# An RWKV stage in a vision tower: channel mixing one step behind the attention half, transposes between keys and channel keys, normalisation on ScalarE

### Which function is being tuned?

```python
for l in range(L):                                   # L = 4
    h = layernorm(x, ln1_w[l], ln1_b[l])
    hh = time_shift(h)
    xk, xv, xr = (h * m[l] + hh * (1 - m[l]) for m in (tmk, tmv, tmr))
    k = xk @ Wk[l].T; v = xv @ Wv[l].T; sr = sigmoid(xr @ Wr[l].T)
    x = x + (sr * wkv(time_decay[l], time_first[l], k, v)) @ Wo[l].T
    h = layernorm(x, ln2_w[l], ln2_b[l])
    hh = time_shift(h)
    xk = h * cmk[l] + hh * (1 - cmk[l])
    xr = h * cmr[l] + hh * (1 - cmr[l])
    kf = square(relu(xk @ Wck[l].T))                 # 1024 channels
    x = x + sigmoid(xr @ Wcr[l].T) * (kf @ Wcv[l].T)
```

### What does the change do?

The channel half of chunk s (its f16 inputs, channel keys, gate, values and second residual) now runs in step s + 1, so the first step has none and the last channel half stands alone behind the last step. The mix that makes its inputs (`mix_b`) stays in step s, at the end of VectorE's step. The two normalisations move from VectorE (subtract, multiply) to ScalarE (`Identity` with scale rs and bias -mean * rs), and GpSimd computes that bias with two more small operations. TensorE runs all six keys, then t2(s), then t1(s + 2), then the channel half of s - 1. On ScalarE norm2(s) stands between the evictions of keys 1 and 2, norm1(s + 2) between those of keys 4 and 5; the exponentials of both channel blocks stand around t2, ahead of t1 and the channel keys. VectorE's step is residual1, statistics2, low_keys_input(s - 1), statistics1, exponents and scan without an interruption, mix_b, mix_a.

```diff
@@ -503,10 +505,10 @@
         sigmoid = made("sigmoid", len(GROUPS))
         gated = made("gated", len(GROUPS))
         res2 = made("res2", len(GROUPS), 2)
-        ve1 = made("ve1", 1)
-        ve2 = made("ve2", 1)
-        rs1_made = made("rs1_made", 1)
-        rs2_made = made("rs2_made", 1)
+        ve1 = made("ve1", 2)
+        ve2 = made("ve2", 2)
+        rs1_made = made("rs1_made", 2)
+        rs2_made = made("rs2_made", 2)
         def credit(eng, *sems):
...
@@ -515,7 +517,23 @@
         def has(step, k):
-            return not isinstance(step[0], int) or CHUNKS * step[0] + step[1] + k < CHUNKS * LAYERS
+            return not isinstance(step[0], int) or 0 <= CHUNKS * step[0] + step[1] + k < CHUNKS * LAYERS
+
+        def layer_of(step):
+
+            return step[0] + step[1] // CHUNKS
+
+        def out_bank(s, i):
+
+            return (3 * NT * s[1] + i) % 2
+
+        def gate_bank(s, i):
+
+            return (3 * NT * (s[1] + 1) + NT + i) % 2
+
+        def value_bank(s, i):
+
+            return (3 * NT * (s[1] + 1) + 2 * NT + i) % 2
         def tok(buf, b):
...
@@ -604,25 +622,31 @@
                 nc.gpsimd.memset(reset[:].rearrange("p (n t) -> p n t", t=TP)[:, :, 0:1], 2 * NEVER).then_inc(zeroed, 1)
                 credit(pool, ve1, ve2, rs1_made, rs2_made, sigmoid, gated, res2)
-                def root(mv, vr_, rs_, stats, ve, done, step):
+                def root(mv, vr_, rs_, nb_, stats, ve, done, step):
                     pool.wait_ge(stats.sem, stats.at(step))
                     pool.sem_inc(carrier, 1)
                     nc.gpsimd.tensor_scalar(vr_, mv[:, :, 1], 1.0, EPS, ALU.mult, ALU.add).then_inc(ve.sem, 1)
+                    nc.gpsimd.tensor_scalar(nb_, mv[:, :, 0], -1.0, 0.0, ALU.mult, ALU.add).then_inc(ve.sem, 1)
+                    pool.wait_ge(ve.sem, ve.at(step, 1))
+                    nc.gpsimd.tensor_tensor(rs_, vr_, half_neg[:, 0:NT], ALU.pow).then_inc(done.sem, 1)
+                    pool.wait_ge(done.sem, done.at(step, 1))
                     pool.wait_ge(ve.sem, ve.at(step))
-                    nc.gpsimd.tensor_tensor(rs_, vr_, half_neg[:, 0:NT], ALU.pow).then_inc(done.sem, 1)
-
-                norm1 = lambda s: root(mv1, vr[:, 0, :], rs1[:], mv1_made, ve1, rs1_made, s)
-                norm2 = lambda s: root(mv2, vr[:, 1, :], rs2[:], mv2_made, ve2, rs2_made, s)
+                    nc.gpsimd.tensor_tensor(nb_, nb_, rs_, ALU.mult).then_inc(done.sem, 1)
+
+                norm1 = lambda s: root(mv1, vr[:, 0, :], rs1[:], nb1[:], mv1_made, ve1, rs1_made, s)
+                norm2 = lambda s: root(mv2, vr[:, 1, :], rs2[:], nb2[:], mv2_made, ve2, rs2_made, s)
                 def step(s):
-                    low_pieces(s, range(2))
+                    channel = later(s, -1) if has(s, -1) else None
+                    if channel:
+                        low_pieces(channel, range(2))
                     norm2(s)
+                    if channel:
+                        low_pieces(channel, range(2, PIECES))
                     if has(s, 2):
                         norm1(later(s, 2))
-                    low_pieces(s, range(2, PIECES))
-                    if not has(s, 1):
-                        norm1(later(s, 1))
-                    residual2(s)
+                    if channel:
+                        residual2(channel)
                 def low_pieces(s, qs):
...
@@ -749,16 +762,19 @@
                 def output(s):
                     wait(ys_made, s)
                     for i, (first, r) in enumerate(TILES):
-                        free_tok(s, 0, i)
-                        product(s, 0, i, ys, Wo, NB).then_inc(wo_ready.sem, 1)
+                        if i >= 2:
+                            wait(res1, s, i - 1)
+                        elif has(s, -2):
+                            wait(cv_out, later(s, -2), NT - 1 + i)
+                        product(s, out_bank(s, i), i, ys, Wo, NB).then_inc(wo_ready.sem, 1)
                 def channel_keys(s):
                     wait(xk_high, s)
                     for m in range(FB):
                         if m >= 2:
                             wait(ck_relu, s, m - 1)
-                        elif has(s, 1):
-                            wait(a_out, later(s, 1), 5 + m)
+                        elif has(s, 2):
+                            wait(a_out, later(s, 2), 5 + m)
                         else:
                             wait(ck_relu, later(s, -1), FB - 1 + m)
                         for h in range(2):
...
@@ -775,53 +791,67 @@
                 def channel_gate(s):
                     wait(mixb, s, 4)
                     for i, (first, r) in enumerate(TILES):
-                        free_tok(s, 1, i)
-                        product(s, 1, i, xr, Wcr, NB).then_inc(cr_ready.sem, 1)
-
-                def channel_values(s):
+                        if i >= 2:
+                            wait(cr_out, s, i - 1)
+                        elif has(s, 1):
+                            wait(res1, later(s, 1), NT - 1 + i)
+                        else:
+                            wait(cv_out, later(s, -1))
+                        product(s, gate_bank(s, i), i, xr, Wcr, NB).then_inc(cr_ready.sem, 1)
+
+                def channel_values(s, tiles):
                     for odd in range(2):
                         wait(ck_sq[odd], s)
-                    for i, (first, r) in enumerate(TILES):
-                        free_tok(s, 2, i)
-                        product(s, 2, i, kf, Wcv, FB).then_inc(cv_ready.sem, 1)
+                    for i in tiles:
+                        if i >= 2:
+                            wait(cv_out, s, i - 1)
+                        else:
+                            wait(cr_out, s, NT - 1 + i)
+                        product(s, value_bank(s, i), i, kf, Wcv, FB).then_inc(cv_ready.sem, 1)
                 def weights(sem_in, s):
                     if s[1] % CHUNKS == 0:
                         layer = s[0] + s[1] // CHUNKS
                         pe.wait_ge(sem_in, layer * 16 + 16)
-                def step(s):
-                    weights(wo_in, s)
-                    output(s)
-                    if has(s, 1):
-                        weights(wa_in, later(s, 1))
-                        keys(later(s, 1), range(4), later(s, -1))
-                    t2(s)
-                    if has(s, 1):
-                        keys(later(s, 1), (4, 5), None)
-                    if has(s, 2):
-                        t1(later(s, 2))
+                def channel_first(s):
                     if s[1] == 0:
                         pe.wait_ge(wck_low, s[0] * PIECES + PIECES)
                     channel_keys(s)
                     weights(wcr_in, s)
                     channel_gate(s)
                     weights(wcv_in, s)
-                    channel_values(s)
+
+                def step(s):
+                    channel = later(s, -1) if has(s, -1) else None
+                    weights(wo_in, s)
+                    output(s)
+                    if has(s, 1):
+                        weights(wa_in, later(s, 1))
+                        keys(later(s, 1), range(6), later(s, -2) if has(s, -2) else None)
+                    t2(s)
+                    if has(s, 2):
+                        t1(later(s, 2))
+                    if channel:
+                        channel_first(channel)
+                        channel_values(channel, range(NT))
                 t1((0, 0), True)
                 weights(wa_in, (0, 0))
                 keys((0, 0), range(6), None)
                 t1((0, 1), True)
+                step((0, 0))
                 with nc.tensor.Fori(0, LAYERS - 1) as l:
-                    for c in range(CHUNKS):
+                    for c in range(1, CHUNKS + 1):
                         step((l, c))
-                for c in range(CHUNKS):
+                for c in range(1, CHUNKS):
                     step((LAYERS - 1, c))
+                channel_first((LAYERS - 1, CHUNKS - 1))
+                channel_values((LAYERS - 1, CHUNKS - 1), range(NT))
             @block.scalar
             def _(act):
-                credit(act, t1_out, t2_out, a_out, e_out, ck_relu, *ck_sq, xk_high, cr_out, cv_out)
+                credit(act, t1_out, t2_out, a_out, e_out, ck_relu, *ck_sq, xk_high, cr_out, cv_out, xn1_made, xn2_made)
                 wait = lambda m, s, j=None: act.wait_ge(m.sem, m.at(s, j))
                 act.wait_ge(pk_in, 16)
                 nc.scalar.activation(pk[:, :, DECAY, :], pk[:, :, DECAY, :], ACT.Exp).then_inc(pk_made, 1)
...
@@ -841,22 +871,32 @@
                             nc.scalar.activation(h[:, b, first:first + width], ps_t[:, bank(q), b * width:(b + 1) * width],
                                                  ACT.Identity, bias=par[:, 0, 1, b:b + 1], scale=par[:, 0, 0, b:b + 1]
                                                  ).then_inc(out_.sem, 1)
-                        if q == 0:
-                            between()
-
```

(157 more changed lines are left out.)

1 line of the change is left out of this document (removed).

### What did one profiled run look like?

How to read it: one execution, slowest core, us unless ns; L and a number is a source line. 1 busy time by engine, 2 the same in 40 slices (tenths; PEclk the granted TensorE clock), 3 DMA queues, 4 the chain that set the end, 5 groups by cost and what they waited for, 6 DMA issues and landing times. The chain is left out here.

```text
span 1809.9 us, 26372 instructions
## 1 busy us (share of the span) xinstructions
PE 1433.7 (79%) x9168; PEld 1100.8 (61%) x9168; DVE 1314.5 (73%) x2504; ACT 689.1 (38%) x1353; POOL 576.2 (32%) x612
## 2 busy tenths in 40 slices
PE   6613899988998889889988977787877763699993
PEld 5512677766776677667766766455555542577773
DVE  3878888897999978988989872556565644656563
ACT  0002534554445524553455233122222221465652
POOL 1840133223321242223322222333535442223233
PEclk9866899999999999999999998898888895799997
DMA  5410000001000010000100000300000001454444
GB/s 189 157 65 12 13 1 1 18 12 49 1 1 18 7 54 1 1 18 7 41 1 1 1 1 31 123 1 1 25 4 21 6 27 70 155 146 94 133 90 118
DMA packets 36015, 77.54 MB, mean 43 GB/s; under 512 B 6648, under 2 KB 24504, under 8 KB 32184
## 3 DMA queue, kind: packets, MB, share of 16 engines
q1 hardware_dynamic: 28856, 66.51, 10.5%
q0 software_dynamic: 7040, 9.52, 3.1%
HBM read 56.40 MB, written 19.61 MB: 42 GB/s over the span
## 5 line engine op out<-in xcount | busy, mean ns | idle before, releaser
L769 PE MATMUL rw_ps_mat<-rw_xk,rw_Wcks 128*128 128x288 f16 x1536 | 217.4, 303 | 50.1 <-ACT rw_relu L893 28.2
L745 PE MATMUL rw_ps_tok<-rw_Wcv,rw_kf 128*128 128x256 f32 (+1 forms) x1536 | 255.2, 345 | 0.0
L745 PEld LDWEIGHTS rw_ps_tok<-rw_Wcv,rw_kf 128*128 128x128 f32 (+1 forms) x1536 | 220.9, 172 | 34.0 <-issue 8.3
L769 PEld LDWEIGHTS rw_ps_mat<-rw_xk,rw_Wcks 128*128 128x128 f16 x1536 | 153.4, 103 | 111.7 <-ACT rw_relu L893 37.4
L643 POOL TENSOR_SCALAR rw_tr<-rw_tr 128x512 f32<-128x512 f32 (+1 forms) x48 | 83.8, 1762 | 431.0 <-ACT rw_tr L905 430.8
L710 PE MATMUL rw_ps_mat<-rw_xa,rw_Wa 128*128 128x288 f32 x768 | 201.2, 420 | 4.6 <-DVE rw_xa L1052 4.6
L710 PEld LDWEIGHTS rw_ps_mat<-rw_xa,rw_Wa 128*128 128x128 f32 x768 | 147.6, 196 | 47.9 <-issue 7.3
L2137 POOL DMA_INDIRECT total<-ep_y,ep_row_i x40 | 68.0, 1699 | 175.0 <-DVE ep_y L2287 169.2
L913 ACT ACTIVATE rw_kv<-rw_ps_tok 128x256 f32<-128x256 f32 (+1 forms) x96 | 33.4, 347 | 221.5 <-PE rw_ps_tok L745 221.3
L1133 DVE RECIPROCAL rw_BB<-rw_PP 128x1152 f32<-128x1152 f32 x16 | 117.5, 7345 | 0.0
L2203 PE MATMUL ep_ps_y<-ep_W2s,ep_hids 128*128 128x256 f16 (+1 forms) x960 | 109.1, 273 | 6.8 <-ACT ep_hids L2243 4.5
(11 more groups left out here) (224 smaller groups left out, 2847.8 us busy)
## 6 DMA issues: line engine op xcount, KB each, us to landing
ep_W<-in_W SPq DMA_DIRECT2D x16, 1024.0 KB, 7.1
tok_pT<-in_patchesT SPq DMA_DIRECT2D x4, 1728.0 KB, 12.2
tok_pR<-in_patches SPq DMA_DIRECT2D x4, 1536.0 KB, 15.6
exp_in<-at_zeros SPq DMA_DIRECT2D x4, 1170.0 KB, 8.0
ep_xr<-exp_in SPq DMA_DIRECT2D x8, 520.0 KB, 4.2
rw_Wck<-in_Wck SPq DMA_DIRECT2D x16, 256.0 KB, 2.6
rw_Wcv<-in_Wcv SPq DMA_DIRECT2D x4, 1024.0 KB, 5.7
rw_Wa<-in_Wkvr SPq DMA_DIRECT2D x4, 768.0 KB, 4.3
```

What stands on the lines that cost most here:

```text
L745: a = nc.tensor.matmul(ps_tok[rows, bank, 0:of.stop - of.start], x[:, m, first:first + r], w[:, m, of], start=(m == 0), stop=(m == depth - 1))
L769: a = nc.tensor.matmul(ps_mat[:, 2 * (m % 2) + h, 0:HALF], Wcks[:, w, b * FF + m * P:b * FF + (m + 1) * P], xk[:, x, b, h * HALF:(h + 1) * ...
```

### How fast was the old version?

| | us |
|---|---|
| median of three runs | 1808.89 |
| the profiled execution, its own time | 1811.84 |
| its span | 1809.9 |
| TensorE matmul busy in the span | 1433.7 (79%) |
| VectorE busy | 1314.5 (73%) |
| ScalarE busy | 689.1 (38%) |
| GpSimd busy | 576.2 (32%) |

### What was expected?

The prediction took TensorE's own chain, with its waits for ScalarE, to set the 57.0 us period. Steady steps +28, layer starts +9 and the longer pipeline +19 gave +56, shaded to +41: 1850 us, range 1805 to 1880.

### What happened to the run time?

Change in run time: +5.1%.

The changed kernel takes 1902.3 us (median of four, 1901.2 to 1909.1) against 1810.1 (median of four): 1.051 times as long, 95% interval 1.0484 to 1.0535. That is 92 us slower, outside the range that was given.

What follows compares the result with a forecast made beforehand.

Steps and rivals of the forecast that it cites:

- the steady steps with the weight pieces: Steady steps: about +2 us each, +28 over 14 steps; GpSimd's weight pieces at three layer starts: +9.
- the longer pipeline, +19: End of the run: one channel half more, +34.7, less 5.5 and 4.9 us idle and about 5 of first step.
- TensorE's chain sets the period, VectorE has slack: Steady step: TensorE's chain with its ScalarE waits sets 57.0 us; taking 3.4 us off VectorE alone buys nothing.
- The way to the other side: If VectorE sets the period: -51 over 15 steps against +19 of fill, about 1777 us; faster given 0.17.
- Channel keys at 26.3 us into a step, net +2 us: Steady step: a serial ScalarE chain starts channel keys 4.1 us later; some 2 us of stalls saved, net about +2.
- its forecast links: ScalarE after key 4: norm1 2.0, key eviction 0.7, exponentials 2.0, t2 evictions 2.6, exponentials 2.0, first of t1 0.9 us.
- The small stalls in the channel keys go away, -2 us: Channel keys on TensorE: without exponentials between them they lose their small stalls, some 2 us a step.
- A longer TensorE pause may keep the clock low: Steady steps: a longer TensorE pause ahead of channel keys may also keep the clock low; no size given.
- Weight pieces at three layer starts, +3 us each: Three layer starts inside the run: GpSimd's weight pieces stand ahead of norm1's root, about +3 us each, +9.
- The shade from +56 to +41: Whole run: sum of +56 lowered to +41, as order effects in ScalarE's queue may come out milder.
- the three terms of the sum: Whole run: steady steps +28, weight pieces at layer starts +9, longer pipeline +19; sum 56 us.

### Why the prediction had the side right and the size wrong

The prediction said slower, 1850 us (1805 to 1880), where 1902.3 was measured: +41 against +92. Its own sum was +56. Two terms of that sum were sized too small: the steady steps with the weight pieces, +37 us, where 54.6 were measured, and the longer pipeline, +19, where the end and the first two steps gave 33.6.

**Main cause, as the runs show it.** With six keys in a row and then both sets of transposes (t2 of the second normalisation, t1 of the first), TensorE has nothing to do from the last key to the channel keys but transposes, and those follow ScalarE's queue: a normalisation, a key eviction, exponentials, t2's evictions, exponentials, t1's evictions. With t2 put back between keys 3 and 4 and the second exponentials behind t1, and nothing else, the kernel took 1856.7 us instead of 1902.3: 46 of the 92 us. With that, the normalisations back on VectorE and GpSimd's last weight pieces behind norm1's root, it took 1819.0 us. The pieces alone were worth 15 us and the normalisation alone 18, each taken out of the full change; 38 us for the two together where the order was already put back. In the kernel before, moving the normalisations alone cost 28 us.

**TensorE's chain sets the period, VectorE has slack: right.** VectorE's busy time fell by 1.8 us a step, not by 3.4 (680.7 to 657.8 us in the 13 steady steps), and it stood idle for 5.48 us ahead of the first residual of a step in the changed kernel. The way to the other side, a VectorE that sets the period and a time of 1777 us, did not happen.

**Channel keys at 26.3 us into a step, net +2 us: the mechanism right, the size short.** They started at 28.0, and an ordinary step grew from 58.4 to 61.7. The chain from norm1 to the channel keys took 10.4 us (383.51 to 393.87), and its forecast links add to 10.2. But it began 17.7 us into the step and not at about 15; from 15 the links give 25.2, so 1.1 us of the forecast 26.3 had no term. Two waits had been left out. Norm2 stands ahead of the eviction of key 2, so keys 4 and 5 started 1.16 us late. And norm1 waited 0.75 us for GpSimd, whose four small operations for it took 5.9 us beside VectorE's scans and exponents (377.55 to 383.47). That the chain itself came out right is in part luck. The ten normalisations had been taken at 0.4 us from VectorE's row, 2.0 for five; they measured 586 ns each, 2.57 us for five. The exponentials, taken at 2.0 us a block, held the queue for 1.7 (390.61 to 392.33). The Trainium skill, page "ScalarE: Activation LUTs", section "What ACT_TABLE_LOAD costs", gives 186 ns + 0.833 ns per element for an ACTIVATE and 93 ns more for each per-partition operand; for 256 elements with bias and scale that is an estimate of 585 ns, and the trace agrees (583 to 602 ns).

**The small stalls in the channel keys go away, -2 us: right.** From their start to the gate they took 13.3 us instead of 16.0.

**A longer TensorE pause may keep the clock low: named, but with no term.** In the 13 steady steps TensorE's busy time for the same matmuls rose by 16.1 us (689.1 to 705.2), with the granted clock at 0.92 instead of 0.98.

**Weight pieces at three layer starts, +3 us each: short in both.** Four steps have them. Three of these took 67.7 to 68.0 us where most others had about 62, and the first, the second step of the stage, 77.0 with the fill of the pipeline in it. With the pieces behind norm1's root one of the three fell to 62.3 us, and the kernel took 1887.5.

**The longer pipeline, +19: it was +33.6.** The end grew by 30.4 us (53.0 to 83.4). Ten us of TensorE's idle time there were to be filled, but in its program t2 of the last step stands ahead of the late channel half, and it still idled 6.90 us in front of it. And the first two steps, with a first step forecast about 5 us shorter, were 3.2 longer together: TensorE stood idle for 17.67 us until VectorE's ys for the second output projection was there, and the second step has the first of the weight pieces. With the pieces behind norm1's root the two took 117.8 us, 2.7 less than before.

**The shade from +56 to +41 had no row behind it.** It moved the centre the wrong way; each of the three terms of the sum was too small already.

What stays open: the normalisation's part and the weight pieces' part were each measured against the full change, where they overlap with the queue, and not against the better order. With all three undone the 13 steps took 57.8 us in the mean and not 59.1; that this comes from channel keys without stalls was read from the trace, and VectorE's new order, which that kernel also has, was not tried apart.

### What carries over to other kernels?

When TensorE is the limit, look at what each other engine's queue holds between two of TensorE's blocks, in order, and keep independent TensorE work (here two keys) beside the evictions: it is the order that costs, though ScalarE is only 41% busy. Relieving an engine with slack gave nothing here, and the engine that takes the work over may stand in the chain: moving two normalisations from a VectorE with slack to ScalarE cost 28 us alone. And a stage put one step later pays one more piece at the end; it is worth it only if the steady steps gain more than that (here, with the order, the normalisations and the weight pieces put back, 13 x 1.3 us against 29.6).

### What did the runs show of the hardware?

A pause of TensorE costs more than its own length. Table by stretches of the changed kernel (us, busy time and count of PE, PEld, DVE, ACT and POOL, then the granted clock, DMA share and GB/s). The first begins behind the last key, the third with the channel keys:

```profile
383.84:389.33 5.49, 1.04 (x9) 0.82 (x8) 1.76 (x3) 5.49 (x12) 0.00 (x0) 1.00 0.00 0
389.33:393.87 4.54, 2.62 (x12) 2.03 (x13) 3.76 (x4) 4.54 (x11) 0.00 (x0) 0.60 0.00 0
393.87:396.50 2.63, 2.63 (x13) 1.66 (x13) 2.63 (x3) 0.97 (x3) 0.00 (x0) 0.50 0.01 3
396.50:407.19 10.69, 10.69 (x86) 8.49 (x85) 10.69 (x6) 9.17 (x14) 0.00 (x0) 0.97 0.01 2
```

After 5.49 us in which TensorE worked only 1.04, the granted clock is at 0.60 in the mean of the next stretch and then at 0.50, that is 1.2 GHz: eight transposes took 1.94 us instead of 1.04. ScalarE's evictions of t1 need them, and with the second exponentials, 1.7 us of ScalarE's queue, moved behind these evictions, ScalarE waited 0.69 us for them and the channel keys came only 1.0 us earlier. In the 10.69 us of channel keys behind, worked without a gap, the granted clock was 0.97. The Trainium skill, page "TensorE: Matmul & The Clock Gate", Part 1, says that the throttled state is the default and activity releases it; the trace agrees, with 0.50 behind the pause and 0.97 where TensorE worked on.

GpSimd's small operations are slow beside some of VectorE's. The same four operations of five elements a partition took 2.6 us (374.01 to 376.61) beside VectorE's statistics and two subtractions, and 5.9 us beside its scans and two-input operations. Timeline of GpSimd after:

```profile
374.60 0.59 POOL L629 TENSOR_SCALAR rw_nb<-rw_mv 128x5 f32<-128x5 f32 x1
...
378.70 1.20 POOL L629 TENSOR_SCALAR rw_nb<-rw_mv 128x5 f32<-128x5 f32 x1
```

The Trainium skill, page "SBUF — State Buffer", section "SBUF: two separate sides", has VectorE and GpSimd share a pair of ports, which an operation of VectorE with two inputs from SBUF, if it starts first, holds to its end while a GpSimd operation that reads SBUF waits. The trace agrees in kind, 0.59 us against 1.20. With the normalisations back on VectorE, the root for norm1 ran beside them and not beside scans: its first operation took 0.20 us (373.36) instead of 1.07, its power 1.17 (373.64) instead of 2.45.
